# Spreading the first attention's queries from SBUF to SBUF instead of through DRAM

**Profiler page.** The page is one execution under the profiler, slowest core; times in us unless marked ns, Lnnn a source line. Parts: engine busy times, 40 slices in busy tenths (PEclk is TensorE's granted clock), DMA queues, the critical chain, the costliest instruction groups (busy, mean ns, idle before and its releaser), DMA issues.

```text
span 910.0 us, 22197 instructions
## 1 busy us (share of the span) xinstructions
PE 718.4 (79%) x8869; PEld 509.8 (56%) x8869; DVE 543.0 (60%) x1273; ACT 401.3 (44%) x951; POOL 281.4 (31%) x260
## 2 busy tenths in 40 slices
PE   4739999899998999989999974394069697436992
PEld 2326666576665766656766644284046365326992
DVE  5607666566765667655667667531576756872554
ACT  3706666555665556645566532142032323203441
POOL 0014333333332333333333200372505242005751
PEclk9969999999999999999999995597589989657997
DMA  3480002210013100030200041384100003007853
GB/s 125 99 188 13 2 1 55 53 26 2 3 36 72 24 3 2 25 83 14 77 2 3 2 145 47 77 197 71 41 0 2 1 0 116 24 24 253 248 157 107
DMA packets 34142, 54.98 MB, mean 60 GB/s; under 512 B 8144, under 2 KB 26576, under 8 KB 33152
## 3 DMA queue, kind: packets, MB, share of 16 engines
q1 hardware_dynamic: 26384, 45.04, 17.7%
q0 software_dynamic: 2912, 5.97, 3.3%
q10 hardware_dynamic: 4752, 2.64, 1.0%
HBM read 44.98 MB, written 8.65 MB: 59 GB/s over the span
## 4 chain that ended last, share of the span: by engine, by line
PE 58%; DMA 15%; DVE 14%; POOL 5%; issue 4%; ACT 2%; SPq 1%; DVEq 0%; ACTq 0%; POOLq 0%
PE banks L1196 13%; PE banks L1255 10%; DMA q<-query_halves 10%; PE banks L1262 6%; PE banks L1310 4%; PE banks L1291 4%; POOL rel_v L479 3%; PE banks L1417 3%; PE banks L1414 2%; PE banks L1427 2%; PE banks L1486 2%; PE banks L1516 2%; PE banks L1229 2%; PE banks L1507 2%; DMA query_halves<-q 2%
## 5 line engine op out<-in xcount | busy, mean ns | idle before, releaser
L659 DVE TENSOR_REDUCE neg_max<-banks 128x1 f32<-128x512 f32 x256 | 175.5, 686 | 178.4 <-PE banks L1262 178.2
L1063 ACT ACTIVATE probs<-banks,neg_max 128x512 f32<-128x512 f32 x256 | 176.1, 688 | 185.3 <-DVE neg_max L659 185.3
L1255 PE MATMUL banks<-rel_k,q2st 128*128 128x512 f16 x512 | 135.2, 387 | 29.5 <-POOL q2st L461 29.5
L457 POOL TENSOR_TENSOR qst<-q,cst_h 128x512 f16<-128x512 f16 x64 | 66.6, 1041 | 277.2 <-PE banks L1262 272.0
L1196 PE MATMUL banks<-cst,probs 128*128 128x128 f32 x1024 | 139.1, 276 | 6.4 <-DVE ring L654 3.3
L1196 PEld LDWEIGHTS banks<-cst,probs 128*128 128x128 f32 x1024 | 120.9, 142 | 36.8 <-issue 10.7
L461 POOL TENSOR_TENSOR q2st<-q,cst_h 128x512 f16<-128x512 f16 x64 | 87.8, 1371 | 53.3 <-DMA q<-query_halves 53.3
L479 POOL DMA_INDIRECT rel_v<-tokens,tok_of x52 | 49.8, 958 | 136.4 <-DVE tok_of L860 62.4
L1255 PEld LDWEIGHTS banks<-rel_k,q2st 128*128 128x128 f16 x512 | 40.0, 98 | 88.6 <-issue 48.3
L654 DVE COPY ring<-banks 128x512 f32<-128x512 f32 x128 | 87.1, 681 | 1.9 <-PE banks L1196 1.8
L1070 ACT COPY ring<-banks 128x512 f32<-128x512 f32 x128 | 74.2, 580 | 22.2 <-PE banks L1196 22.2
(11 more groups left out here) (200 smaller groups left out, 981.8 us busy)
## 6 DMA issues: line engine op xcount, KB each, us to landing
ring<-in_experts_dram SPq DMA_DIRECT2D x23, 516.0 KB, 4.9
q<-query_halves SPq DMA_DIRECT2D x8, 1024.0 KB
ring<-in_experts_dram SPq DMA_DIRECT2D x29, 129.0 KB, 3.7
rel_v<-in_rel_v_dram SPq DMA_DIRECT2D x1, 3584.0 KB, 33.3
tokens<-x_norm SPq DMA_DIRECT2D x8, 256.0 KB, 2.3
rel_v<-in_w_dram SPq DMA_DIRECT2D x1, 2048.0 KB, 7.7
results_by_expert<-k ACTq DMA_DIRECT2D x29, 64.0 KB, 3.4
ring<-in_w_dram SPq DMA_DIRECT2D x1, 1792.0 KB, 7.2
```

Of the source, the lines that this page charges most:

```text
L659: dve.tensor_reduce(neg_max[:, n % 4:n % 4 + 1], scores_bank(n), AX.X, ALU.max, negate=True).then_inc(max_ready, 1)
L1063: act.activation(probs[:, n % 4, :], scores_bank(n), ACT.Exp, bias=neg_max[:, n % 4:n % 4 + 1], accum_out=row_sum[:, b, g:g + 1]).then_inc ...
L1255: pe.matmul(scores_bank(n), q2st[:, u, HQ * b:HQ * b + HQ].rearrange("p q l h -> p (q l h)"), rel_k[:, half, XW - L - QG * g:XW - QG * g], ...
```

**Old kernel.**

| what | value |
|---|---|
| time, median of 3 runs | 915.02 us (914.73 to 916.17) |
| profiled execution, its own time | 911.83 us |
| its span | 910.0 us |
| PE busy | 718.4 us, 79% of the span |
| DVE busy | 543.0 us, 60% |
| ACT busy | 401.3 us, 44% |
| POOL busy | 281.4 us, 31% |
| chain that ended last: PE / DMA / DVE | 58% / 15% / 14% of the span |
| in it, the read `q<-query_halves` and the store `query_halves<-q` | 10% and 2% |
| store, per transfer, and read, per transfer | 128 KB, 1024 KB |

**Reference program.**

```python
Q = (x @ Wq.T + bq).reshape(B, L, H, dk).transpose(0, 2, 1, 3)
K = (x @ Wk.T + bk).reshape(B, L, H, dk).transpose(0, 2, 1, 3)
...
scores = jnp.einsum('bhld,bhrd->bhlr', Q, K) * scale
scores = scores + jnp.einsum('bhld,lrd->bhlr', Q, rel_k)
attn = jax.nn.softmax(scores, axis=-1)
out = jnp.einsum('bhlr,bhrd->bhld', attn, V)
out = out + jnp.einsum('bhlr,lrd->bhld', attn, rel_v)
```

**Change tried.** Queries go straight from `q4` to `q2`: one transfer for each half and each of four heads, whose source is 8 partitions (the dimensions of that head), each row of 2048 half-precision values repeated for 8 destination partitions. The DRAM tensor, its store and the wait between are gone. So that the 8 rows of a head repeat in place as wanted, the host permutes rows of Wq, Wk and their biases, the relative keys, and two masks. The late inputs are issued before the first spread.

```diff
+            for n, src in enumerate((t["bv0"], t["bv1"], t["bout"])):
+                sp.dma_start(brow[:, n, :], src.partition_broadcast(P)).then_inc(s_brow, 16)
+            sp.dma_start(rb_row[:, :], t["router_b"].partition_broadcast(P)).then_inc(s_rt, 16)
+            sp.dma_start(rw[:, :, :], t["router_w"]).then_inc(s_rt, 16)
+            sp.dma_start(rel_v[:, :, :].rearrange("p y d -> p (y d)"),
+                         bass.AP(t["rel_v"].tensor, 0, [[DK, P], [1, YW * DK]])).then_inc(s_relv, 16)
+            sp.dma_start(pick_lane, t["pick_lane"]).then_inc(s_pick, 16)
             def spread_queries(lb):
 
                 u = lb % 2
                 sp.wait_ge(pr_done, HQ if lb == 0 else NPREP + HQ * lb)
-                for a in range(2):
-                    sp.dma_start(q_rows[lb, a].rearrange("d h x -> h d x"),
-                                 q4[64 * a:64 * a + 32, u].rearrange("p b q l -> p (b q l)")).then_inc(s_qput, 16)
-                sp.wait_ge(s_qput, 32 * (lb + 1))
                 if lb == 0:
                     sp.wait_ge(n_norm, B)
                 if lb >= 2:
                     sp.wait_ge(st_ready, GLB * (lb - 1))
-                w = H4 * B * HQ * LB
                 for a in range(2):
-                    sp.dma_start(q2[64 * a:64 * a + 64, u].rearrange("p h x l -> p (h x l)"),
-                                 bass.AP(q_rows.tensor, (2 * lb + a) * DK * w, [[0, QG], [w, DK], [1, w]])).then_inc(s_q2, 16)
+                    for h in range(H4):
+                        rows = q4[64 * a + h:64 * a + 32:H4, u].rearrange("p b q l -> p (b q l)")
+                        sp.dma_start(q2[64 * a:64 * a + 64, u, h].rearrange("p x l -> p (x l)"),
+                                     bc(rows.unsqueeze(1), [DK, QG, B * HQ * LB])).then_inc(s_q2, 16)
...
             spread_queries(0)
-            for n, src in enumerate((t["bv0"], t["bv1"], t["bout"])):
-                sp.dma_start(brow[:, n, :], src.partition_broadcast(P)).then_inc(s_brow, 16)
-            sp.dma_start(rb_row[:, :], t["router_b"].partition_broadcast(P)).then_inc(s_rt, 16)
-            sp.dma_start(rw[:, :, :], t["router_w"]).then_inc(s_rt, 16)
-            sp.dma_start(rel_v[:, :, :].rearrange("p y d -> p (y d)"),
-                         bass.AP(t["rel_v"].tensor, 0, [[DK, P], [1, YW * DK]])).then_inc(s_relv, 16)
-            sp.dma_start(pick_lane, t["pick_lane"]).then_inc(s_pick, 16)
...
-                                   bc(m_h4.unsqueeze(1).unsqueeze(1), shape), ALU.mult)
+                                   bc(m_quad.unsqueeze(1).unsqueeze(1), shape), ALU.mult)
                 if k % GLB == 0:
-                    pool.wait_ge(s_q2, 16 * 2 * (lb + 1))
+                    pool.wait_ge(s_q2, 16 * 2 * H4 * (lb + 1))
...
-                        act.wait_ge(s_qput, 32 * lb)
+                        act.wait_ge(s_q2, 16 * 2 * H4 * lb)
```

More of the change, by code:

```diff
@@ L146, in adaln_kernel @@
         token, spare, m_head = const("token"), const("spare"), const("m_head")
-        cst_h = sb("cst_h", [P, 2 * P + H4 + QG], F16)
+        cst_h = sb("cst_h", [P, 2 * P + 2 * H4 + QG], F16)
         ones, strict = cst_h[:, 0:P], cst_h[:, P:2 * P]
         m_h4, m_query = cst_h[:, 2 * P:2 * P + H4], cst_h[:, 2 * P + H4:2 * P + H4 + QG]
+        m_quad = cst_h[:, 2 * P + H4 + QG:2 * P + 2 * H4 + QG]
         vec = sb("vec", [P, P])
@@ L276, in adaln_kernel @@
         y_list = nc.dram_tensor("results_by_expert", [T0 * P, D], F32).ap()
-        q_rows = nc.dram_tensor("query_halves", [NLB, 2, DK, H4, B * HQ * LB], F16).ap()
         r_rows = nc.dram_tensor("relative_values", [NLB, H, DK, QG, B * GLB], F32).ap()
@@ L282, in adaln_kernel @@
         s_relk, s_relv, s_brow, s_rt, s_pick = sem("relk_loaded"), sem("relv_loaded"), sem("brow_loaded"), sem("router_loaded"), sem("pick_loaded")
-        s_qput, s_q2, s_rput, s_rin = sem("queries_stored"), sem("queries_spread"), sem("relative_stored"), sem("relative_loaded")
+        s_q2, s_rput, s_rin = sem("queries_spread"), sem("relative_stored"), sem("relative_loaded")
         s_xagain, s_wmod2 = sem("x_loaded_again"), sem("wmod2_loaded")
@@ L400, in _ @@
             sp.wait_ge(st_ready, GLB * (NLB - 1))
-            sp.wait_ge(s_q2, 16 * 2 * NLB)
+            sp.wait_ge(s_q2, 16 * 2 * H4 * NLB)
             sp.dma_start(x_tok, t["x"].rearrange("b (c p) d -> p (b c) d", p=P)).then_inc(s_xagain, 16)
@@ L463, in _ @@
             pool.wait_ge(s_csil, 1)
-            pool.wait_ge(s_qput, 32 * NLB)
+            pool.wait_ge(s_q2, 16 * 2 * H4 * NLB)
             pool.tensor_copy(c_row, bc(csil[:, :, :].rearrange("p n b -> p (n b)").unsqueeze(2), [P, 2 * B, P])).then_inc(s_crow, 1)
@@ L1560, in constants @@
     cst = np.concatenate([np.asarray(parts[k], np.float32) for k in CST], 1)
-    i8 = p // DK % QG
+    i8 = p % QG
     cst_h = np.concatenate([np.ones((P, P)), p[None, :] > p[:, None], (p[:, None] // DK % H4) == np.arange(H4)[None, :],
-                            i8[:, None] == QG - 1 - np.arange(QG)[None, :]], 1).astype(np.float16)
+                            i8[:, None] == QG - 1 - np.arange(QG)[None, :],
+                            (p[:, None] % H4) == np.arange(H4)[None, :]], 1).astype(np.float16)
     return cst, cst_h, pick_lane
@@ L1579 @@
     for at_row, name in ((R_BQ, "bq"), (R_BK, "bk")):
-        rows[at_row:at_row + HQ] = _np.tile(a["L0_attn_" + name].reshape(HQ, 1, 32), (1, 4, 1)).reshape(HQ, P)
-    weights = [a["L0_attn_" + n] for n in ("Wq", "Wk", "Wv", "Wo")] + [a["L1_attn_Wqkv"][P * j:P * j + P] for j in range(3)] + [a["L1_attn_Wout"]]
+        bias = a["L0_attn_" + name].reshape(HQ, H4, DK).transpose(0, 2, 1)
+        rows[at_row:at_row + HQ] = _np.tile(bias.reshape(HQ, 1, 32), (1, 4, 1)).reshape(HQ, P)
+    by_dim = [a["L0_attn_" + n].reshape(HQ, H4, DK, D).transpose(0, 2, 1, 3).reshape(P, D) for n in ("Wq", "Wk")]
+    weights = by_dim + [a["L0_attn_" + n] for n in ("Wv", "Wo")] + [a["L1_attn_Wqkv"][P * j:P * j + P] for j in range(3)] + [a["L1_attn_Wout"]]
     delta = _np.arange(-(L - 1), L) + MAXLEN - 1
@@ L1589 @@
     table = a["L0_attn_relative_k"][at].T
-    rel_k = _np.tile(_np.concatenate([table[:, i:i + XW] for i in range(QG)], 0), (2, 1))
+    rel_k = _np.tile(_np.stack([table[:, i:i + XW] for i in range(QG)], 1).reshape(QG * DK, XW), (2, 1))
     given = {
```

**Effect.** Run time went down by 3.3%.

The changed kernel takes 885.71 us (median of 4 runs, 883.61 to 886.8) where the kernel before takes 915.22 us: ratio 0.9674, 95% interval 0.9653 to 0.9695, so 29.5 us or 3.3% less. The two profiled executions differ by 25.0 us in span (910.0 and 885.0), 4.5 us less than the medians: the profiled execution of the kernel before (911.83 us) was faster than all of its timed ones, that of the changed kernel (886.8 us) was the slowest of its four.

The account below looks back on a forecast made before the run. TensorE's 29.5 us of waiting for the query store and spreading read was taken to set the end; about 14 us at the start, 9.1 us of pauses and some 3 us of clock gave 26 us: 889 us, 8 in 10 between 878 and 903.

Parts of the forecast that it names:

- TensorE's waits for the spread: In the attention: TensorE idles 20.4 us before the first step and 9.1 us in three later pauses, 29.5 us setting the end.
- the late inputs slow the first read by 4.65 us: At the start: the first spreading read took 25.56 us beside the late inputs, the second 20.91 us without them.
- The spread of 16 us: New SBUF-to-SBUF transfer: 64 rows on each of eight engines, 12 us, plus about 4 us issue and landing, replacing 25 to 30.
- About 14 us at the start: First spread starts near 29.2 us and lands near 45 us in place of 59.3 us, about 14 us gained.
- the later pauses go altogether: Later stages: each gains about 9 us on a pause of 3 us, so all 9.1 us of TensorE's pauses go.
- Some 3 us of matmuls at half clock: Around the long pause TensorE's granted clock was 0.55; shorter pauses should give back some 3 us of half-speed matmuls.
- The sum of 26 us: Whole kernel: gains from the start, the later pauses and the half-speed matmuls together, giving 889 us.
- The forecast way to a slower kernel: Spread rows, few source partitions each read eight times, go at a third of the rate: spread 36 us, 954 us; slower 0.08.

**Why the prediction was right in its sum and where its terms were off.**

The main cause of the measured outcome: the time in which a stage's queries are spread fell from 26.3 us and more (31.0 us the first time, beside the late inputs) to 19.0 us, and TensorE had been waiting for that spread at the start and three times later. So the attention's first relative scores came 12.8 us earlier, and the attention behind them was 14.7 us shorter. With the spread made late again by two stores that nothing reads, one after the other ahead of it in the later stages (28.1 to 28.7 us), and no other change there, TensorE paused 16.8 us in all, the attention was 22.1 us longer than in the changed kernel, and the time was 907.92 us.

- That TensorE's waits for the spread, 20.4 us at the start and 9.1 us in three later pauses, lie on the path that sets the end: right. After the change it waits 8.4 us at the start and not at all later, and the attention ends 27.5 us earlier.
- That the late inputs slow the first read by 4.65 us: right, at 4.34 us. With the early loading alone the first read took 21.22 us in place of 25.56, the relative scores started 5.2 us earlier and the kernel took 911.0 us. With the early loading alone taken back out of the changed kernel the spread from SBUF took 23.5 us in place of 19.0.
- The spread of 16 us, 12 us for rows of 4 KB at the old store's 0.19 us each and 4 us for issue and landing: too short; it took 19.0 us. The new transfer did use half of the engines (share 0.41 to 0.47) as foreseen, but a row took 0.27 us, so that 64 rows on each of eight engines are 17 us and 2 us are left for the rest. The Trainium skill's page "DMA: Bandwidth & Descriptors", section "Why a DMA increments its semaphore by 16 and not by 1", says that a transfer runs on the largest number of engines up to 16 that divides the outermost sizes of both sides. The trace agrees: the source has 8 rows outermost, and the share was 0.47. Why a row takes 0.08 us longer when it goes to SBUF, and is read eight times over, no run here shows.
- About 14 us at the start: 12.8 us (60.9 to 48.1 us). That a spread 3 us too long cost so little here was luck: the forecast counted from 29.2 us, where the old store's transfer stands in the chain, and the issues of the spread began at 27.5 us. The early loading gives 5.2 us of the 12.8, the missing store and its wait 4.4 us (with them put back the start was at 52.5 us), and the remaining 3.2 us come from the shorter transfer itself (52.5 us against 55.7 us with the early loading alone).
- That the later pauses go altogether: right, with 7.5 to 8.0 us saved in the second and the fourth stage in place of the forecast 9. The margin is in GpSimd and TensorE: GpSimd still waits 0.3 to 0.5 us for the spread at two of the stages, and TensorE has work for about 4.4 us beyond that. So a spread that took some 23 us from start to use would cost nothing, and beyond that each microsecond costs about one in a stage: pauses of 2.3 us at 24.9 us, of 3.7 us at 26.3 us and of 6.0 us at 28.7 us. The third stage of the kernel before, which paused 1.0 us at 27.2 us, is an exception: there TensorE had lost 1.4 us for another reason just ahead of it. The shorter transfer alone would nearly have done there: with the store put back the later stages lost 1.8 of their 14.7 us.
- Some 3 us of matmuls at half clock, reckoned from the long pause at the start: wrong in place, and near in size by luck. Behind the first wait the first four relative products still take 1.86 us, as before, so nothing came back there. It is behind the later pauses that time came back: the attention shrank by 14.7 us where the pauses had been 9.1 us, 5.6 us more. The kernel that only loads the late inputs first, and still pauses, shows how. Its TensorE timeline (start us, us, work, idle before) and its busy time by stretch (from:to us, length, then busy us of PE, PEld, DVE, ACT and POOL with counts, the granted clock, the DMA share and GB/s):

```profile
167.99 1.89 PE L1255 MATMUL banks<-rel_k,q2st 128*128 128x512 f16 x4 [4.10 <-POOL q2st L461]
169.67 1.81 PE L1196 MATMUL banks<-cst,probs 128*128 128x128 f32 x8
171.41 0.61 PE L1262 MATMUL banks<-k,qst 128*32 128x512 f16 x8
171.85 0.61 PE L1291 MATMUL banks<-ring,rel_v 128*16 128x128 f32 x16
172.40 1.04 PE L1255 MATMUL banks<-rel_k,q2st 128*128 128x512 f16 x4
173.27 1.04 PE L1196 MATMUL banks<-cst,probs 128*128 128x128 f32 x8
174.24 0.61 PE L1262 MATMUL banks<-k,qst 128*32 128x512 f16 x8
```

```profile
168.00:170.00 2.00, 2.00 (x6) 0.98 (x7) 0.00 (x0) 0.00 (x0) 2.00 (x2) 0.50 0.00 0
170.00:172.00 2.00, 2.00 (x24) 1.55 (x26) 0.14 (x1) 0.59 (x1) 0.26 (x1) 0.69 0.04 8
172.00:174.00 2.00, 2.00 (x31) 1.36 (x20) 1.75 (x3) 0.99 (x3) 0.00 (x0) 1.00 0.00 0
```

After a pause of 4.1 us the granted clock is 0.50, the 1.2 GHz level, and the same two groups of matmuls take 3.42 us (167.99 to 171.41) where at full clock they take 1.84 us (172.40 to 174.24): 1.6 us lost behind one pause. The three pauses are not alike. In the kernel before, whose rows follow, they were of 3.7, 1.0 and 4.4 us, and behind the one of 1.0 us the four products took 1.04 us, the full-clock time:

```profile
172.76 1.83 PE L1255 MATMUL banks<-rel_k,q2st 128*128 128x512 f16 x4 [3.75 <-POOL q2st L461]
290.85 1.04 PE L1255 MATMUL banks<-rel_k,q2st 128*128 128x512 f16 x4 [0.95 <-POOL q2st L461]
407.07 1.89 PE L1255 MATMUL banks<-rel_k,q2st 128*128 128x512 f16 x4 [4.39 <-POOL q2st L461]
412.15 1.04 PE L1255 MATMUL banks<-rel_k,q2st 128*128 128x512 f16 x4
```

Behind its two long pauses the next relative products came 4.45 us (172.76 to 177.21) and 5.08 us (407.07 to 412.15) later, where at full clock it is 2.82 us: 1.6 and 2.3 us lost, 3.9 us together. TensorE's busy time says the same, 437.7 us in the attention before and 433.7 us after. Of the 1.7 us that are left of the 5.6, 1.5 us are idle time of TensorE that the profile puts to no other engine (3.1 us before, 1.6 us after); no run shows its cause, and it stood in no term. After pauses of 0.7 and 1.0 us, with the store put back and with a quicker trip through DRAM in the later stages only, and after one of 2.3 us with that trip, the next four relative products took 1.04 us too.

The sum of 26 us came out at 29.5 us in the medians and at 25.0 us in the two profiled spans. The term for the start was too large by 1.2 us, that for the half clock too small by 0.9 us, and that for the pauses held; with the 1.7 us that stood in no term they make the 27.5 us of the attention. The part behind it took 2.5 us longer in the profiled execution of the changed kernel than in that of the kernel before. What the medians gained beyond 27.5 us no profile shows.

The forecast way to a slower kernel, rows at a third of the store's rate, did not come about: 0.27 us a row in place of the 0.57 us that this means. Its price of 954 us was also too low by its own terms: 64 rows at 0.57 us are 36 us, and with the 4 us for issue and landing that the 16 us hold the spread would be 40 us and the time about 970 us.

**What to carry to other kernels.**

A transfer that feeds a later stage has a deadline, set by the work that its consumers still have: past it its lateness is paid nearly in full, and here behind pauses of 3.7 us and more again in the clock, and ahead of it a shorter transfer buys nothing. So read for each stage how long the consumer waits, and how much of that the bottleneck engine feels, before pricing a faster transfer. Before taking out a trip through DRAM, look at the order of its rows, at what shares the engines with it, and at what could be loaded in a quiet stretch ahead of it.

**What the runs showed of the hardware that was not expected.**

- The spread was slowed by transfers issued behind it: with 4 MB of late inputs issued after it, it took 23.5 us in place of 19.0, while the share of the 16 engines rose from 0.47 to 0.97.
- The same 256 KB of queries took 4.0 us to store with four heads outermost and 2.0 to 2.8 us as one run of 32 rows.
- After one of the pauses of 4.0 us the clock fell late: in the kernel that only loads the late inputs first, the first four relative products behind it still took 1.04 us (402.08 us, granted clock 1.00 up to 403 us), and then it was 0.59 and 0.56 in the next two stretches of 2 us.
- The query products at the start ended 0.8 to 1.5 us earlier in the kernels that load the late inputs early (spread issued at 26.9 to 27.5 us, against 28.3 to 28.4 us in the two that don't). It is part of the 5.2 us above. The granted clock is shown as 1.00 there in all of them, and no run explains it.
